# A tile's result ahead of the low parts, and the last two tiles' sums made beforehand

## The chip, the cores and the metric

The kernel runs on one core of one Trainium2 chip. What counts is the device time of one launch in microseconds. TensorE multiplies matrices, VectorE (DVE) and ScalarE (ACT) work on rows of SBUF and PSUM, GpSimd (POOL) here mostly issues indirect DMAs, and SyncE (SP) issues the plain ones.

## What is computed

Each token row is normalised. The output is the row itself, plus a state-space layer of the normalised row (a scan over the sequence, with a skip term), plus a mixture of eight experts, each a two-layer network with an exact gelu. A token counts for one expert, and only if it ranks within that expert's capacity; the experts see zero in place of a token that isn't theirs, so every expert adds the constant row that it makes of zero.

```python
x = L0_attn_u                                    # 16 x 512 x 256
xn = _layernorm(x, axis=-1)
x = x + _L0_attn_ref(xn, ...) + _L0_ffn_ref(xn, ...)
# in the experts' part, for each expert:
    xi = inputs * me[..., None]                  # me: 1 for its kept tokens, else 0
    h = jax.nn.gelu(xi @ W1e + b1e, approximate=False)
    return (acc + (h @ W2e + b2e), None)
```

So a token's output row is: its base row (x plus the state-space layer), plus a constant row (all experts' rows of zero with their biases, `c_bc`), plus, if the token is kept, its expert's row less that expert's row of zero (`g_bc`).

## The kernel before

The first 190 us normalise, scan and store the rows, split the weights, route the tokens and build lists of token indices by expert. From there the kernel works through 39 tiles of 256 slots, numbered 0 to 38 (`NT` = 39), each of one expert. The matrices are split into a high and a low float16 part, and three products make up one, so a tile has 48 matmuls in `up` and 48 in `down`.

**TensorE**, in the step of tile j: the transposes of tile j+1 (L882), `up(j)` (L900 to 902), `down(j-1)` (L929 to 931). Behind the last step, 37, it runs `up(38)`, `down(37)` and `down(38)`; the second half of `down(38)` has a PSUM area of its own, and the first half tells of its end by `f_half`. `down(j)` waits for each quarter of tile j's low parts (`f_hlo`).

**ScalarE**, in step j: the high part of the next input (`split_x`, L676); then, four times, gelu of a quarter of the activations into `h32` (L686), and that quarter's high part (L694). `h32` is one buffer, so a quarter waits for VectorE's low part of the tile before.

**VectorE**, in step j, in this order: `x_low(j+1)`, the low part of the next input (L1359, from PSUM); `h_parts(j)`, four low parts of activations (L1376), each behind ScalarE's high part; `result(j-3)`, the expert's row times the keep mask plus the base row (L1400, two halves), then plus the constant row (L1407) into `og`; `drained(j-1)`, the scaled product out of PSUM less the expert's row of zero, into `yr` (L1388). `result` waits for the tile's base rows, and for the scatter of two tiles before, which reads the same `og`.

**GpSimd**, in its step m: the input rows of tile m are gathered (L463, two issues), behind the transposes of tile m-2; tile m-7 is scattered to the output (L501), behind its `result`; base rows of tile m-5 are gathered into `bg` (L511). Between these stand small operations as gates (L402) and index copies. In steps 39 and 40 it also gathers the base rows of tiles 37 and 38 into `xg`, where the input rows were (`last_base`, L475). So the order at the end is: scatter 33, base rows 35, base rows 38, scatter 34, base rows 36, scatter 35, 36, 37, and 38 in two halves (L487, behind `f_end`).

The steps of tiles 10 to 37 are a hardware loop; those before are written out. VectorE's order behind the loop (L1473 to 1493) is `h_parts(38)`, `result(35)`, `drained(37)`, `result(36)`, `result(37)`, and then, for each half of tile 38, three operations one behind the other (L1488, 1491, 1493). `link` (L990) makes VectorE wait for the end of the operation that it wraps.

Of the kernel before, what the change touches and what calls it, by code (L numbers as in the profile page):

```python
# [8 lines left out]
ALU = mybir.AluOpType  # L9
AX = mybir.AxisListType  # L10

P = 128


def moe_ssm_kernel(nc, u, log_lambda, B_w, C_w, D_w, waff, W1, b1, W2, b2, threshold, out, xn_dram, base_dram, num_dram):
# [39 lines left out]
    with ExitStack() as ctx:  # L55
# [314 lines left out]
        def _(pool):  # L370
# [110 lines left out]
            def out_and_base(t_out, t_base, ro, rb, gate_no):  # L481
                if isinstance(t_out, int) and t_out == NT - 1:
                    for h in range(2):
                        pool.wait_ge(s["f_end"], h + 1)
                        gate(gate_no)
                        gate_no = gate_no + 1
                        g.indirect_dma_start(out=out_rows,  # L487
                                             out_offset=bass.IndirectOffsetOnAxis(
                                                 ap=(idx_x if ending(t_out) else idx_b)[:, 2 * ro + h:2 * ro + h + 1], axis=0),
                                             in_=og[ro % 2][:, h * D:(h + 1) * D], in_offset=None,  # L490
                                             bounds_check=bound, oob_is_err=False).then_inc(sc[ro % 2], 16)
                    return gate_no
                if is_tile(t_out):
# [5 lines left out]
                if is_tile(t_out):  # L499
                    for h in range(2):  # L500
                        g.indirect_dma_start(out=out_rows,  # L501
                                             out_offset=bass.IndirectOffsetOnAxis(
                                                 ap=(idx_x if ending(t_out) else idx_b)[:, 2 * ro + h:2 * ro + h + 1], axis=0),
                                             in_=og[ro % 2][:, h * D:(h + 1) * D], in_offset=None,
                                             bounds_check=bound, oob_is_err=False).then_inc(sc[ro % 2], 16)
                if is_tile(t_base) and not ending(t_base):
                    pool.wait_ge(s["ib"], t_base + 1)
# [478 lines left out]
        def _(dve):  # L986
# [390 lines left out]
                                           in1=hhi[p][:, cs], op0=ALU.mult, op1=ALU.subtract).then_inc(s["f_hlo"], 1)  # L1377

            halves = [slice(h * D, (h + 1) * D) for h in range(2)]

            def drained(j, p):
                e = dve.value_load(tile_expert[0:1, bass.ds(j, 1)], min_val=0, max_val=E - 1)
# [8 lines left out]

            def result(j, p, k):
                dve.wait_ge(s["f_yr"], j + 1)
                if ending(j):
                    dve.wait_ge(gl[p], 32)
                else:
                    dve.wait_ge(gb[p], k * 32 + 32)
                rows = xg[p] if ending(j) else bg[p]
                for h, hs_ in enumerate(halves):
                    last = v.scalar_tensor_tensor(out=yr[p][:, hs_], in0=yr[p][:, hs_],  # L1400
                                                  scalar=mask_slot[:, bass.ds(j * 2 + h, 1)], in1=rows[:, hs_],
                                                  op0=ALU.mult, op1=ALU.add)
                last.then_inc(s["f_ym"], 1)
                dve.wait_ge(s["f_ym"], j + 1)
                if not (isinstance(k, int) and k == 0):
                    dve.wait_ge(sc[p], k * 32)
                v.tensor_tensor(og[p].rearrange("p (h d) -> p h d", h=2), yr[p].rearrange("p (h d) -> p h d", h=2),  # L1407
                                c_bc[:, :].rearrange("p (a d) -> p a d", a=1).to_broadcast([P, 2, D]),
                                ALU.add).then_inc(s["f_o"], 1)

            def step(j, p, k):
                x_low(j + 1, 1 - p)
                h_parts(j, p)
                if isinstance(j, int) and j < 4 + LATE:
                    low_part(EARLY + j - 4, late_at(EARLY + j - 4))
# [54 lines left out]
            with dve.Fori(PEEL // 2, NT // 2) as i:  # L1470
                for p in range(2):
                    step(i * 2 + p, p, i)
            h_parts(NT - 1, 0)  # L1473
            result(NT - 4, 1, (NT - 4) // 2)
            drained(NT - 2, 1)
            result(NT - 3, 0, (NT - 3) // 2)
            result(NT - 2, 1, (NT - 2) // 2)

            es = [dve.value_load(tile_expert[0:1, bass.ds(NT - 1, 1)], min_val=0, max_val=E - 1)] * 2
            dve.wait_ge(s["f_o"], NT - 2)  # L1480
            dve.wait_ge(gl[0], 32)
            dve.wait_ge(sc[0], (NT // 2) * 32)
            for h, hs_ in enumerate(halves):
                if h == 0:
                    dve.wait_ge(s["f_half"], 1)
                else:
                    dve.wait_ge(s["f_y"], NT)
                link(v.scalar_tensor_tensor(out=yr[0][:, hs_], in0=ps_o[0][:, hs_] if h == 0 else ps_h[0][:, 0:D],  # L1488
                                            scalar=inv_out[:, bass.ds(es[h], 1)],
                                            in1=g_bc[:, bass.ds(es[h] * D, D)], op0=ALU.mult, op1=ALU.subtract))  # L1490
                link(v.scalar_tensor_tensor(out=yr[0][:, hs_], in0=yr[0][:, hs_], scalar=mask_slot[:, 2 * NT - 2 + h:2 * NT - 1 + h],
                                            in1=xg[0][:, hs_], op0=ALU.mult, op1=ALU.add))
                v.tensor_tensor(og[0][:, hs_], yr[0][:, hs_], c_bc[:, :], ALU.add).then_inc(s["f_end"], 1)


# [27 lines left out]
```

## Time and profile before

| what | value |
|---|---|
| time, median of 3 runs | 624.22 us (624.05 to 627.39) |
| time of the profiled execution | 626.37 us |
| its span, first to last instruction | 624.6 us |
| TensorE busy, mean granted clock | 577.1 us, 0.973 |
| VectorE busy | 425.9 us |
| ScalarE busy | 432.8 us |
| GpSimd busy | 438.7 us |

The span is the time from the first to the last instruction of the profiled execution; 1.8 us of its time lie outside. Busy times are sums over the whole span. "Idle before" in a row is the idle time of the engine ahead of the instruction, with what ended it.

### The profile page before, as it was taken

Reading aid. Unit: us, or ns where it says so; the run is one execution under the profiler, and the core shown is the slowest. Engines: PE = TensorE matmul, PEld = TensorE weight load, DVE = VectorE, ACT = ScalarE, POOL = GpSimd, SP = SyncE. Lnnn points to the kernel's source line nnn. Section 1 sums busy time; section 2 is a strip of 40 time slices with the busy share of each in tenths; the row PEclk is TensorE's granted clock in tenths of the full one; section 3 lists DMA queues with packets and bytes.
Section 4 is the critical chain, followed back from the end, with each engine's and each line's share of the span. In section 5 each row is a group of like instructions: output and inputs, shape, how many; then the busy total and the mean of one; then the engine's idle time right before and its main releaser. Section 6 shows DMA issues by size and latency. Waiting matters only on the chain.

```text
span 624.6 us, 16610 instructions
## 1 busy us (share of the span) xinstructions
PE 577.1 (92%) x4661; PEld 496.5 (79%) x4662; DVE 425.9 (68%) x840; ACT 432.8 (69%) x783; POOL 438.7 (70%) x621
## 2 busy tenths in 40 slices
PE   2998878987989999999999999999999999999992
PEld 1675655665879998898898989889898988989882
DVE  5799998888978988866555645555564555556454
ACT  4887769846879967876767576676757666675750
POOL 2897886701166625887887888888888888888855
PEclk9997987989899999999999999999999999999997
DMA  8994776637310315412222211122212212111110
GB/s 303 414 403 145 274 265 198 225 129 258 136 52 19 120 35 178 134 56 63 68 84 76 74 58 53 58 74 67 62 52 60 69 44 71 59 55 34 56 43 30
DMA packets 33588, 72.63 MB, mean 116 GB/s; under 512 B 6519, under 2 KB 19088, under 8 KB 33552
## 3 DMA queue, kind: packets, MB, share of 16 engines
q1 hardware_dynamic: 21488, 46.67, 20.8%
q0 software_dynamic: 11232, 25.20, 13.2%
q10 hardware_dynamic: 832, 0.31, 0.2%
q8 instruction: 19, 0.31, 0.2%
q14 instruction: 17, 0.14, 0.1%
HBM read 50.64 MB, written 27.00 MB: 124 GB/s over the span
## 4 chain that ended last, share of the span: by engine, by line
PE 72%; ACT 7%; DVE 7%; issue 5%; DMA 3%; SPq 3%; POOL 2%; ACTq 0%; DVEq 0%; POOLq 0%
PE ps_bu L929 10%; PE ps_bu L931 10%; PE ps_bu L930 10%; PE ps_t L900 5%; PE ps_t L902 5%; PE ps_t L901 5%; PE ps_y L900 5%; PE ps_y L902 5%; PE ps_y L901 5%; DMA xn_rows<-area 3%; ACT work L646 3%; SPq L286 2%; PE ps_y L768 2%; PE ps_bu L752 1%; PE ps_g L882 1%
## 5 line engine op out<-in xcount | busy, mean ns | idle before, releaser
L1376 DVE SCALAR_TENSOR_TENSOR ring<-ring,h_scale 128x512 f16<-128x512 f32 x156 | 116.1, 752 | 138.3 <-ACT ring L694 137.5
L929 PE MATMUL ps_bu<-area,ring 128*128 x616 | 167.9, 273 | 0.4 <-issue 0.4
L930 PE MATMUL ps_bu<-area,ring 128*128 x616 | 167.9, 273 | 0.0
L931 PE MATMUL ps_bu<-area,ring 128*128 x616 | 167.9, 273 | 0.0
L694 ACT ACTIVATE ring<-ring,bwt 128x512 f16<-128x512 f32 x144 | 103.9, 722 | 27.5 <-ACT ring L686 27.5
L501 POOL DMA_INDIRECT out<-ring,idx_b x74 | 94.5, 1278 | 17.2 <-issue 12.4
L463 POOL DMA_INDIRECT work<-xn_rows,idx_x x70 | 86.0, 1228 | 24.8 <-issue 24.2
L686 ACT ACTIVATE ring<-ps_t,b1t,inv_in 128x256 f32<-128x256 f32 x156 | 78.6, 556 | 31.8 <-PE ps_t L902 26.4
L511 POOL DMA_INDIRECT work<-base_rows,idx_b x74 | 79.5, 1074 | 17.0 <-issue 15.6
L900 PE MATMUL ps_t<-work,area 128*128 128x256 f16 x312 | 85.1, 273 | 1.9 <-ACT work L595 1.8
L900 PE MATMUL ps_y<-work,area 128*128 128x256 f16 x312 | 85.0, 273 | 0.0
L901 PE MATMUL ps_t<-work,area 128*128 128x256 f16 x312 | 85.0, 273 | 0.0
L901 PE MATMUL ps_y<-work,area 128*128 128x256 f16 x312 | 85.0, 273 | 0.0
L902 PE MATMUL ps_y<-work,area 128*128 128x256 f16 x312 | 85.0, 273 | 0.0
L902 PE MATMUL ps_t<-work,area 128*128 128x256 f16 x312 | 85.0, 273 | 0.0
L402 POOL TENSOR_TENSOR small<-ones 128x1 f32<-128x1 f32 x153 | 52.8, 345 | 41.5 <-DVE ring L1407 12.5
L686 ACT ACTIVATE ring<-ps_y,b1t,inv_in 128x256 f32<-128x256 f32 x156 | 78.1, 552 | 0.0
L929 PEld LDWEIGHTS ps_bu<-area,ring 128*128 128x128 f16 x616 | 60.3, 98 | 7.5 <-issue 0.6
L930 PEld LDWEIGHTS ps_bu<-area,ring 128*128 128x128 f16 x616 | 60.3, 98 | 7.1
L931 PEld LDWEIGHTS ps_bu<-area,ring 128*128 128x128 f16 x616 | 60.3, 98 | 7.0
L416 POOL TENSOR_TENSOR area<-area,work 128x256 f32<-128x256 f32 x64 | 55.1, 894 | 3.5 <-ACT area L567 1.8
L411 POOL TENSOR_SCALAR work<-d_bc,work 128x256 f32<-128x256 f32 x64 | 32.7, 531 | 28.2 <-DVE work L1030 13.4
(296 smaller groups left out, 1076.1 us busy)
## 6 DMA issues: line engine op xcount, KB each, us to landing
ring<-L_ffn_W SPq DMA_DIRECT2D x14, 1024.0 KB, 6.3
xn_rows<-area SPq DMA_DIRECT2D x8, 1024.0 KB, 8.9
base_rows<-area SPq DMA_DIRECT2D x8, 1024.0 KB, 7.0
area<-L_attn_u SPq DMA_DIRECT2D x7, 1024.0 KB, 18.0
work<-L_ffn_W SPq DMA_DIRECT2D x3, 1024.0 KB, 5.7
area<-L_ffn_W SPq DMA_DIRECT2D x3, 1024.0 KB, 5.6
work<-base_rows,idx_b POOLq DMA_INDIRECT x74
out<-ring,idx_b POOLq DMA_INDIRECT x74
```

What stands on the lines that cost most here:

```text
L463: g.indirect_dma_start(out=xg[r % 2][:, h * D:(h + 1) * D], out_offset=None, in_=xn_dram, in_offset=bass.IndirectOffsetOnAxis(ap=idx_all[: ...
L501: g.indirect_dma_start(out=out_rows, out_offset=bass.IndirectOffsetOnAxis(ap=(idx_x if ending(t_out) else idx_b)[:, 2 * ro + h:2 * ro + h ...
L511: g.indirect_dma_start(out=bg[rb % 2][:, h * D:(h + 1) * D], out_offset=None, in_=base_dram, in_offset=bass.IndirectOffsetOnAxis(ap=idx_b[ ...
L686: ins = a.activation(h32[:, c * W:(c + 1) * W], ps_h[qt][:, c % CQ * W:(c % CQ + 1) * W], ACT.Gelu, bias=b1t[:, bass.ds(e * C + c, 1)], sc ...
L694: a.activation(hhi[p][:, cs], h32[:, cs], ACT.Copy, scale=h_act[:, bass.ds(e * 4 + qt, 1)]).then_inc(s["f_hhi"], 1)
L900: t.matmul(dst, wh, xhi[p][:, k, :], start=(k == 0), stop=False)
L901: t.matmul(dst, wh, xlo[p][:, k, :], start=False, stop=False)
L902: last = t.matmul(dst, wl, xhi[p][:, k, :], start=False, stop=(k == K - 1))
L929: t.matmul(dst, hh, wh, start=(c == 0), stop=False)
L930: t.matmul(dst, hh, wl, start=False, stop=False)
L931: last = t.matmul(dst, hl, wh, start=False, stop=(c == C - 1))
L1376: v.scalar_tensor_tensor(out=hlo[p][:, cs], in0=h32[:, cs], scalar=h_scale[:, bass.ds(e, 1)], in1=hhi[p][:, cs], op0=ALU.mult, op1=ALU.sub ...
```

## The change

In the hardware loop `result(j-3)` is moved ahead of `h_parts(j)`. Behind the loop the order becomes `result(35)`, `result(36)`, `kept_share(37)`, `h_parts(38)`, the two halves of `joined(37)`, `kept_share(38)`, the two halves of `joined(38)`. `kept_share` changes a tile's base rows in `xg` in place: less the keep mask times the expert's row of zero, plus the constant row; it also makes the product of mask and output scale. `joined` is then one operation per half: the product out of PSUM times that scale, plus the row in `xg`. The scatters of tiles 37 and 38 read `xg` in place of `og`, and the last step no longer waits for an earlier scatter.

```diff
-                                             in_=og[ro % 2][:, h * D:(h + 1) * D], in_offset=None,
+                                             in_=(xg if ending(t_out) else og)[ro % 2][:, h * D:(h + 1) * D], in_offset=None,
...
+            minus, share = [small[:, 86:88], small[:, 88:90]], [small[:, 90:92], small[:, 92:94]]
+
+            def kept_share(j, p):
+
+                e = dve.value_load(tile_expert[0:1, bass.ds(j, 1)], min_val=0, max_val=E - 1)
+                dve.wait_ge(gl[p], 32)
+                v.tensor_scalar(minus[p], mask_slot[:, 2 * j:2 * j + 2], -1.0, None, ALU.mult)
+                link(v.tensor_tensor(share[p], mask_slot[:, 2 * j:2 * j + 2], inv_out[:, bass.ds(e, 1)].to_broadcast([P, 2]), ALU.mult))
+                for h, hs_ in enumerate(halves):
+                    last = v.scalar_tensor_tensor(out=xg[p][:, hs_], in0=g_bc[:, bass.ds(e * D, D)], scalar=minus[p][:, h:h + 1],
+                                                  in1=xg[p][:, hs_], op0=ALU.mult, op1=ALU.add)
+                link(last)
+                link(v.tensor_tensor(xg[p].rearrange("p (h d) -> p h d", h=2), xg[p].rearrange("p (h d) -> p h d", h=2),
+                                     c_bc[:, :].rearrange("p (a d) -> p a d", a=1).to_broadcast([P, 2, D]), ALU.add))
+
+            def joined(p, h, src):
+                return v.scalar_tensor_tensor(out=xg[p][:, halves[h]], in0=src, scalar=share[p][:, h:h + 1],
+                                              in1=xg[p][:, halves[h]], op0=ALU.mult, op1=ALU.add)
...
             def result(j, p, k):
                 dve.wait_ge(s["f_yr"], j + 1)
-                if ending(j):
-                    dve.wait_ge(gl[p], 32)
-                else:
-                    dve.wait_ge(gb[p], k * 32 + 32)
-                rows = xg[p] if ending(j) else bg[p]
+                dve.wait_ge(gb[p], k * 32 + 32)
+                rows = bg[p]
...
             def step(j, p, k):
                 x_low(j + 1, 1 - p)
+                if not isinstance(j, int):
+                    result(j - 3, 1 - p, k - 2 + p)
+                    h_parts(j, p)
+                    drained(j - 1, 1 - p)
+                    return
                 h_parts(j, p)
...
+            result(NT - 4, 1, (NT - 4) // 2)
+            result(NT - 3, 0, (NT - 3) // 2)
+            kept_share(NT - 2, 1)
             h_parts(NT - 1, 0)
-            result(NT - 4, 1, (NT - 4) // 2)
-            drained(NT - 2, 1)
-            result(NT - 3, 0, (NT - 3) // 2)
-            result(NT - 2, 1, (NT - 2) // 2)
-
-            es = [dve.value_load(tile_expert[0:1, bass.ds(NT - 1, 1)], min_val=0, max_val=E - 1)] * 2
-            dve.wait_ge(s["f_o"], NT - 2)
-            dve.wait_ge(gl[0], 32)
-            dve.wait_ge(sc[0], (NT // 2) * 32)
-            for h, hs_ in enumerate(halves):
-                if h == 0:
-                    dve.wait_ge(s["f_half"], 1)
-                else:
-                    dve.wait_ge(s["f_y"], NT)
-                link(v.scalar_tensor_tensor(out=yr[0][:, hs_], in0=ps_o[0][:, hs_] if h == 0 else ps_h[0][:, 0:D],
-                                            scalar=inv_out[:, bass.ds(es[h], 1)],
-                                            in1=g_bc[:, bass.ds(es[h] * D, D)], op0=ALU.mult, op1=ALU.subtract))
-                link(v.scalar_tensor_tensor(out=yr[0][:, hs_], in0=yr[0][:, hs_], scalar=mask_slot[:, 2 * NT - 2 + h:2 * NT - 1 + h],
-                                            in1=xg[0][:, hs_], op0=ALU.mult, op1=ALU.add))
-                v.tensor_tensor(og[0][:, hs_], yr[0][:, hs_], c_bc[:, :], ALU.add).then_inc(s["f_end"], 1)
+            dve.wait_ge(s["f_y"], NT - 1)
+            joined(1, 0, ps_o[1][:, 0:D])
+            joined(1, 1, ps_o[1][:, D:2 * D]).then_inc(s["f_o"], 1)
+            kept_share(NT - 1, 0)
+            dve.wait_ge(s["f_half"], 1)
+            joined(0, 0, ps_o[0][:, 0:D]).then_inc(s["f_end"], 1)
+            dve.wait_ge(s["f_y"], NT)
+            joined(0, 1, ps_h[0][:, 0:D]).then_inc(s["f_end"], 1)
```

## Rows read from the trace of the kernel before

**Rows 1.** The page: its span, and the engines' busy time with the weight loads.

```profile
span 624.6 us, 16610 instructions
PE 577.1 (92%) x4661; PEld 496.5 (79%) x4662; DVE 425.9 (68%) x840; ACT 432.8 (69%) x783; POOL 438.7 (70%) x621
```

**Rows 2.** Chain that ended last, in order of time (start, length, what): transposes.

```profile
280.59 0.44 PE ps_num L882 x4
...
564.42 0.44 PE ps_num L882 x4
...
586.25 0.44 PE ps_num L882 x4
```

**Rows 3.** Waits from 300 to 596 us, longest in total first (total, times, longest).

```profile
DVE ring L1376 <- ACT ring L694: 125.5, 109, 1.7
```

**Rows 4.** Timeline of TensorE (start, length, operation, idle before): an early wait, the last matmul.

```profile
82.14 1.97 PE L734 MATMUL ps_t<-ident,area 128*128 128x128 f32 x8 [1.73 <-ACT area L567]
...
612.62 0.27 PE L931 MATMUL ps_t<-area,ring 128*128 x1
```

**Rows 5.** Chain that ended last, in order of time: two pieces near its end.

```profile
613.04 2.58 DMA out<-ring,idx_b
...
619.24 1.00 POOL out L487
```

**Rows 6.** Timeline of VectorE: waits for landings, and the first low part of tile 38.

```profile
292.05 0.88 DVE L1400 SCALAR_TENSOR_TENSOR ring<-ring,work 128x256 f32<-128x256 f32 x2 [1.30 <-DMA work<-base_rows,idx_b]
...
600.82 0.75 DVE L1376 SCALAR_TENSOR_TENSOR ring<-ring,h_scale 128x512 f16<-128x512 f32 x1 [1.82 <-ACT ring L694]
...
615.96 0.48 DVE L1488 SCALAR_TENSOR_TENSOR ring<-ps_bu,inv_out,work 128x256 f32<-128x256 f32 x1 [2.50 <-DMA out<-ring,idx_b]
```

**Rows 7.** Timeline of VectorE: parts of the loop steps of tiles 36 and 37.

```profile
577.08 0.68 DVE L1359 SCALAR_TENSOR_TENSOR work<-ps_g,work 128x512 f16<-128x512 f32 x1
579.41 0.75 DVE L1376 SCALAR_TENSOR_TENSOR ring<-ring,h_scale 128x512 f16<-128x512 f32 x1 [1.65 <-ACT ring L694]
...
584.76 0.75 DVE L1376 SCALAR_TENSOR_TENSOR ring<-ring,h_scale 128x512 f16<-128x512 f32 x1 [1.07 <-ACT ring L694]
585.43 0.87 DVE L1400 SCALAR_TENSOR_TENSOR ring<-ring,work 128x256 f32<-128x256 f32 x2
586.34 0.69 DVE L1407 TENSOR_TENSOR ring<-ring,c_bc 128x512 f32<-128x512 f32 x1
...
593.77 0.75 DVE L1376 SCALAR_TENSOR_TENSOR ring<-ring,h_scale 128x512 f16<-128x512 f32 x1 [1.07 <-ACT ring L694]
595.60 0.75 DVE L1376 SCALAR_TENSOR_TENSOR ring<-ring,h_scale 128x512 f16<-128x512 f32 x1 [1.07 <-ACT ring L694]
```

**Rows 8.** Timeline of GpSimd: issues and one gate, early in the loop and late.

```profile
287.81 1.08 POOL L511 DMA_INDIRECT work<-base_rows,idx_b  x1 [0.15 <-issue]
...
291.73 1.05 POOL L463 DMA_INDIRECT work<-xn_rows,idx_x  x1 [0.45 <-issue]
...
298.25 1.08 POOL L511 DMA_INDIRECT work<-base_rows,idx_b  x1 [0.15 <-issue]
...
568.81 1.27 POOL L463 DMA_INDIRECT work<-xn_rows,idx_x  x1 [0.40 <-issue]
...
593.97 1.45 POOL L475 DMA_INDIRECT work<-base_rows,idx_x  x1 [0.15 <-POOL small L402]
595.73 1.50 POOL L475 DMA_INDIRECT work<-base_rows,idx_x  x1 [0.31 <-issue]
597.96 0.19 POOL L402 TENSOR_TENSOR small<-ones 128x1 f32<-128x1 f32 x1 [0.73 <-DVE ring L1407]
...
601.16 1.36 POOL L511 DMA_INDIRECT work<-base_rows,idx_b  x1 [0.16 <-POOL small L402]
```

**Rows 9.** One line's instructions, the expert's load in h_parts (least, median, most ns).

```profile
L1364 DVEq TENSOR_LOAD <-bwt x39: 298/304/553, 188.0 to 598.3; - x39
```

**Rows 10.** Busy time by stretch (PE, PEld, DVE, ACT, POOL, granted clock, DMA).

```profile
82.00:85.40 3.40, 3.26 (x10) 2.36 (x11) 3.23 (x7) 2.03 (x3) 3.23 (x4) 0.51 0.78 319
```

More of the change, by code:

```diff
@@ L503, in out_and_base @@
                                                  ap=(idx_x if ending(t_out) else idx_b)[:, 2 * ro + h:2 * ro + h + 1], axis=0),
-                                             in_=og[ro % 2][:, h * D:(h + 1) * D], in_offset=None,
+                                             in_=(xg if ending(t_out) else og)[ro % 2][:, h * D:(h + 1) * D], in_offset=None,
                                              bounds_check=bound, oob_is_err=False).then_inc(sc[ro % 2], 16)
```

## The prediction

> **What bounds the kernel now.** I read the page first, then the chain of work that ended last, the waits of the tile loop, the timelines of VectorE and GpSimd in one late loop step and at the end, and last the views that give prices. The page says that TensorE is busy for 577.1 of 624.6 us and VectorE and GpSimd for far less [rows 1]; the mean hides where each matters.
>
> In the tile loop TensorE sets the pace alone. Its transposes start a tile, and they stand at 564.42 and, two tiles later, at 586.25 [rows 2]: 10.915 us for a tile, of which 0.44 are transposes and 96 matmuls take the rest, 0.1091 us each. In the waits from 300 to 596 us no row has TensorE as the waiter; the largest one is VectorE, which waits 125.5 us in all for ScalarE's high parts [rows 3]. So an edit that only reorders VectorE inside the loop is worth nothing there, as long as nothing it delays reaches TensorE.
>
> Behind the last loop step this changes. The last matmul starts at 612.62 [rows 4], so TensorE ends at 612.89 and the last `down` (48 matmuls, 5.2 us) began at about 607.5. The last scatter is issued only at 619.24 [rows 5], and the span ends 5.36 us after that. What ends last between the two is not TensorE: `drained(37)`, `result(36)` and `result(37)` stand behind `h_parts(38)`, GpSimd then scatters tiles 36 and 37 one after the other, and the final step waits until tile 36's rows, issued at 613.04, have landed 2.58 us later [rows 5]. VectorE idles 2.50 us for that and starts at 615.96 [rows 6], 3 us after TensorE is done.
>
> **The loop's part of the change.** Nothing is added or removed there: `result(j-3)` (0.88 + 0.02 + 0.69 us, from 585.43) moves ahead of `h_parts(j)`, whose four operations start at 579.41 and end with the one at 584.76 [rows 7]. Its wait for tile j-3's base rows moves too. What is queued behind that wait is `h_parts(j)`, `drained(j-1)` and the next `x_low`; who waits for them is ScalarE (`h32` free), and TensorE one tile later. From its first issue to the operation that reads it, a base gather takes 4.24 us: issue at 287.81 [rows 8], read at 292.05 after a wait for just that landing [rows 6]. In the step of tile 36, `x_low` starts at 577.08 and is done at 577.76 [rows 7]. The base rows that its `result(33)` wants are issued 6.5 us behind the gather at 568.81, as 298.25 lies behind 291.73 [rows 8], and with the collisions told of below some 7.3 behind it: near 576.2, so they are there near 580.4. VectorE will therefore idle some 2.6 us in `result`, and `h_parts` starts near 582.1 instead of 579.41. But its last operation waits for ScalarE until 584.76 in either order, and 582.1 + 3 x 0.67 = 584.1 (0.67 is the spacing from 584.76 to 585.43): it still ends on time. TensorE needs these parts only for `down(36)`, behind the transposes and 48 matmuls of `up(37)`: 586.25 + 0.44 + 5.24 = 591.9. The wait costs nothing, covered by 6.4 us; with that cover gone each microsecond would count once per tile, 28 times.
>
> GpSimd is the second queue moved past. An issue of it that starts just inside one of VectorE's low-part operations takes longer: 1.45 us at 593.97 (behind the operation at 593.77) and 1.50 at 595.73 (behind 595.60), where 1.08 is the price without [rows 7, 8]. This holds it back: its gather lies 11.14 us behind TensorE's transposes of two tiles before at 291.73 (against 280.59) and 4.39 at 568.81 (against 564.42) [rows 2, 8]. One round in the catching up took 10.44 us, from 287.81 to 298.25 [rows 8]. In the new order the low parts come in one bunch behind `result`, and follow GpSimd's landing. A round then meets `result` once and the bunch three or four times; at 0.3 to 0.5 each on some 9.2 us (an estimate: 10.44 less about three such collisions) this is 10.3 to 10.6, still under 10.915, so it catches up by 0.3 to 0.6 per tile and over the 26 tiles reaches the place where ScalarE's fixed times of the third and fourth low part hold it, as now.
>
> **The end, step by step.** The two issues for tile 38's base rows (593.97, 595.73) meet tile 37's low parts as before, since these are ScalarE's times, and end at 597.23. The gate behind them waited 0.73 us for `result(34)`; now that is done near 590, and the gate starts at 597.25 instead of 597.96. Base rows 36 were issued 3.20 us after that gate (601.16) [rows 8]: 600.45, plus one collision with `result(35)` near 599 (0.5): 600.95. Landed and read 4.24 later: 605.2. Here the new order bites: `result(36)` now stands **ahead of** `h_parts(38)`, which started at 600.82 [rows 6].
> - `result(36)`: 0.88 + 0.02 + 0.69, to 606.8.
> - `kept_share(37)`: two operations of two columns (not in the trace; for both at least the gap of 0.02 between two operations and at most 0.88, what two of 256 columns take; I take 0.45 with the link), two of 256 columns 0.88, one of 512 at 0.69, links: 2.1, to 608.9.
> - `h_parts(38)` first loads the tile's expert: the load alone is 0.30 [rows 9]; with address and waits I take 0.7. First low part 609.6, its end 610.35; the fourth ends at 609.6 + 3 x 0.67 + 0.75 = 612.4.
> - TensorE's `down(38)` starts at 610.4, not 607.5: a new stall of 2.9 us. It ends 30 matmuls (3.3 us) after the fourth part: 615.9.
> - `joined(37)` 612.3 to 613.2; GpSimd's gate and two issues with a collision, 613.5 to 616.3; `kept_share(38)` and the first `joined(38)` are done by 615.8. Gate, then the last two issues at 616.7 and 618.1. The other branch (615.9 + 0.1 + 0.48 + gate 0.35 = 616.8) is earlier by 1.3.
>
> So the last issue moves from 619.24 to 618.1: removed are about 3 us of landing wait and two of three chained operations per half (each 0.5), and 2.9 us of TensorE stall take most of it back. One price is left, the clock. Earlier in the run TensorE idled 1.73 us ahead of 82.14 [rows 4], and the stretch 82.00 to 85.40 ran at a granted 0.51, the lower of the two levels, 1.2 GHz [rows 10]. A stall of 2.9 us will probably do the same. A stretch of 3.4 us at half speed loses 1.7; 1.3 are covered by the GpSimd branch, so 0.4 is left: 618.5. The bounds are 0 and 5.2 (all 48 matmuls at half speed).
>
> **The sum:** 619.24 - 618.5 = 0.7 us less. The profiled execution's 626.37 (span 624.6 and 1.8 around it) would be 625.7; against the median of the runs, 624.22, it is **623.5**.
>
> **The rivals.**
> 1. *GpSimd gains a lead.* If it passes tile 37's low parts before 593.77, base rows 36 land by 601.5, `h_parts(38)` ends near 608.9 and TensorE hardly waits (end 612.9). Then the last issue is bound by GpSimd's own queue at 614.7: 4.5 us less, 619.7. For it: a round without collisions has 1.7 us to spare. Against it: it needs 1.8 us of lead just where the fixed low parts stop it now. Chance 0.18; partial leads give 620 to 622.
> 2. *The slower side: the stall drops the clock for the whole last `down`.* Place: TensorE between 607.5 and the end. Price: 5.2 us on 615.9, so 621.1, and 0.9 more to the last issue at 622.0: 2.8 us later, 627.0. It decides from a loss of 2.4 us on `down(38)`: 1.3 are covered by GpSimd's branch and 1.1 are what the change gains without any loss. For it: the low stretch at 82 us [rows 10]. Against it: that stretch is 3.4 us long, a loss of 1.7. Chance 0.10. The Trainium skill (TensorE: Matmul & The Clock Gate, Part 1: The HAM clock gate) says that TensorE is throttled to 1.2 GHz whenever it has lately been idle, and that only sustained work releases it: by that rule this change's stall works against it. The trace agrees on the fall (0.51 behind an idle time of 1.73 us).
> 3. *GpSimd doesn't catch up.* If the bunched round takes over 10.7 us it arrives at the end a low part later or more: base rows 36 land at 607.4 or after, and all that follows moves with them: 625.7, and up to 629 at 10.9 and over. Against it is the 10.44 round in the old order. Chance 0.14.
> 4. *It doesn't do what it says*: results in the loop are not earlier, because the landing ends their wait; that is part of my forecast.
>
> **How the numbers follow.** Forecast 0.58, rivals 0.18, 0.10, 0.14. The range goes from rival 1 to just over rival 2, 619.6 to 627.4, and leaves out the far part of rival 3 and a little at each end. A change of 0.5%, 3.1 us, is about what a measurement of this kernel can tell from none. Under 621.1 lie most of rival 1 and a little of the forecast: 0.18. Over 627.3: half of rivals 2 and 3, 0.13. Between: 0.69.
>
> **What would show it.** Right: no TensorE wait in the loop; VectorE's wait for base rows appearing in nearly every loop step; `h_parts(38)` starting near 609.6 behind a wait for base rows; TensorE idle near 608 to 610; a lower granted clock after that; no landing wait ahead of the last `joined`; last issue near 618.5. Wrong: base rows 36 landing before 602 (rival 1) or after 607 (rival 3), or TensorE waiting inside the loop, which would break the first step.

## The result and the profile after

The changed kernel takes **619.53 us** (median of 5 runs, 619.1 to 621.26) against 624.22 for the kernel before (5 runs, 623.94 to 627.39): a ratio of **0.9919**, 95% interval 0.99 to 0.9939. That is 4.7 us less where the forecast had 0.7 less; the time lies 0.07 us below the range's lower end of 619.6, beside the first rival's 619.7. The profiled execution took 621.26 us.

The page, as in [rows 1]: its span is 5.1 us shorter, VectorE does the same amount of work, and GpSimd is busy for 12.8 us less although it issues the same transfers.

```profile
span 619.5 us, 16611 instructions
PE 583.8 (94%) x4661; PEld 501.4 (81%) x4662; DVE 426.0 (69%) x843; ACT 432.8 (70%) x783; POOL 425.9 (69%) x621
```

Most of that is in the tile loop. The busy time by stretch for 300 to 596 us (columns as in [rows 10]) of the kernel before:

```profile
300.00:596.00 296.00, 296.00 (x2714) 266.54 (x2712) 161.67 (x271) 195.98 (x352) 244.65 (x333) 1.00 0.20 62
```

and of the changed one:

```profile
300.00:596.00 296.00, 296.00 (x2714) 266.52 (x2713) 167.69 (x277) 195.34 (x352) 235.60 (x334) 1.00 0.20 62
```

TensorE (first figure behind the length) is busy all the time in both, at the full clock: the loop runs no faster. GpSimd (the fifth) needs 9.05 us less for the same rounds. The waits of the same stretch, as in [rows 3]: VectorE's wait for ScalarE shrinks from 125.5 to 73.9 us, and a wait for base rows has come in, but only 16 times.

```profile
DVE ring L1376 <- ACT ring L694: 73.9, 85, 1.1
...
DVE ring L1415 <- DMA work<-base_rows,idx_b: 28.8, 16, 7.0
```

The timeline of GpSimd in the changed kernel: one round early in the loop, the gate ahead of a late input gather, and the end. It answers to [rows 8].

```profile
349.31 1.05 POOL L463 DMA_INDIRECT work<-xn_rows,idx_x  x1 [0.45 <-issue]
350.66 1.26 POOL L463 DMA_INDIRECT work<-xn_rows,idx_x  x1 [0.30 <-issue]
...
352.43 1.41 POOL L501 DMA_INDIRECT out<-ring,idx_b  x1 [0.16 <-POOL idx_b L498]
...
359.11 1.05 POOL L463 DMA_INDIRECT work<-xn_rows,idx_x  x1 [0.45 <-issue]
...
564.14 0.19 POOL L402 TENSOR_TENSOR small<-ones 128x1 f32<-128x1 f32 x1 [0.38 <-PE ps_num L882]
...
565.12 1.05 POOL L463 DMA_INDIRECT work<-xn_rows,idx_x  x1 [0.40 <-issue]
...
596.80 1.07 POOL L511 DMA_INDIRECT work<-base_rows,idx_b  x1 [0.16 <-POOL small L402]
...
609.49 0.19 POOL L402 TENSOR_TENSOR small<-ones 128x1 f32<-128x1 f32 x1 [4.25 <-DVE work L1396]
...
614.11 0.99 POOL L487 DMA_INDIRECT out<-work,idx_x  x1 [0.16 <-issue]
```

A round early in the loop takes 359.11 - 349.31 = 9.80 us with two stretched issues in it (1.26 and 1.41 where 1.0 is the price alone), against TensorE's 10.9. Late in the loop the gate ahead of the input gather **waits for TensorE's transposes** (564.14, 0.38 us): GpSimd has caught up with TensorE altogether. In the kernel before, the same gather was still late at 568.81 [rows 8] and no gate waited for transposes.

The timeline of TensorE: transposes of two tiles in the loop, the wait in the last `down`, and the last matmul.

```profile
563.45 0.49 PE L882 MATMUL ps_num<-ident,work 128*128 128x128 f32 x3
...
585.29 0.49 PE L882 MATMUL ps_num<-ident,work 128*128 128x128 f32 x3
...
606.57 0.27 PE L931 MATMUL ps_bu<-area,ring 128*128 x1
606.89 0.28 PE L929 MATMUL ps_bu<-area,ring 128*128 x1
...
612.06 0.27 PE L931 MATMUL ps_t<-area,ring 128*128 x1
```

Two tiles take 585.29 - 563.45 = 21.84 us, 10.92 each, as before [rows 2]. The gather of 565.12 lies 1.67 us behind its transposes; before, by the same two rows of the timeline, it was 4.55 (568.81 less 564.26; the forecast's 4.39 counts from the chain's 564.42). I call this GpSimd's **lag**. In the last `down` TensorE waits for 606.89 - 606.57 - 0.11 = 0.21 us for `h_parts(38)`.

The timeline of VectorE: one step early in the loop, one late, and the end (answering to [rows 6, 7]).

```profile
350.18 0.88 DVE L1415 SCALAR_TENSOR_TENSOR ring<-ring,work 128x256 f32<-128x256 f32 x2 [3.00 <-DMA work<-base_rows,idx_b]
...
352.19 2.08 DVE L1376 SCALAR_TENSOR_TENSOR ring<-ring,h_scale 128x512 f16<-128x512 f32 x3 [0.40 <-ACT ring L686]
...
565.42 0.87 DVE L1415 SCALAR_TENSOR_TENSOR ring<-ring,work 128x256 f32<-128x256 f32 x2
...
600.92 0.88 DVE L1415 SCALAR_TENSOR_TENSOR ring<-ring,work 128x256 f32<-128x256 f32 x2 [1.97 <-DMA work<-base_rows,idx_b]
...
602.86 0.17 DVE L1386 TENSOR_SCALAR small<-work 128x2 f32<-128x2 f32 x1 [0.33 <-issue]
...
604.24 0.75 DVE L1392 TENSOR_TENSOR work<-work,c_bc 128x512 f32<-128x512 f32 x1
605.87 2.74 DVE L1376 SCALAR_TENSOR_TENSOR ring<-ring,h_scale 128x512 f16<-128x512 f32 x4 [0.89 <-ACT ring L694]
608.53 0.87 DVE L1396 SCALAR_TENSOR_TENSOR work<-ps_bu,small,work 128x256 f32<-128x256 f32 x2
...
612.37 0.48 DVE L1396 SCALAR_TENSOR_TENSOR work<-ps_t,small,work 128x256 f32<-128x256 f32 x1 [0.54 <-PE ps_t L931]
```

At 350.18 VectorE waits 3.00 us for base rows, and three low parts follow in one bunch at 352.19. At 565.42 it doesn't wait: with the small lag the rows are there. At the end the base rows of tile 36 are issued at 596.80 (601.16 before [rows 8]) and read at 600.92; `result(36)`, `kept_share(37)` and a register load stand between that and the first low part of tile 38 at 605.87. The chain that ended last goes the same way, from this landing through the load to VectorE and on to the scatters; two pieces of it:

```profile
598.18 2.65 DMA work<-base_rows,idx_b
...
605.02 0.31 DVEq L1364
```

**Where the 5.1 us of the span are.** Executions of one kernel differ in when the last tile starts: the transposes of tile 38 start at 585.29 here and at 583.51 in a second profile of the same kernel (below). In the kernel before they started at

```profile
586.09 0.49 PE L882 MATMUL ps_num<-ident,work 128*128 128x128 f32 x3
```

in TensorE's timeline (the chain in [rows 2] counts from 586.25, the end of the matmul ahead). So ends are compared behind this point from here on. The last issue was 619.24 - 586.09 = 33.15 us behind it and is now 614.11 - 585.29 = 28.82: **4.33 us** come from the end. The other 0.80 are the earlier start, less than the 1.78 us by which two profiles of one kernel differ there, so I don't count them as an effect of the change. And 4.3 of 624 is 0.7%, what the medians show within their interval.

### The profile page after: what moved, and what is told of

It reads as the page before. It is cut to its first block, busy times and chain, and to the rows that moved or that the text cites. A ratio compares the mean times of both kernels' runs of the same rounds, so it can differ in the third digit from the quotient of the medians.

```text
span 619.5 us, 16611 instructions
## 1 busy us (share of the span) xinstructions
PE 583.8 (94%) x4661; PEld 501.4 (81%) x4662; DVE 426.0 (69%) x843; ACT 432.8 (70%) x783; POOL 425.9 (69%) x621
## 4 chain that ended last, share of the span: by engine, by line
PE 70%; DVE 10%; issue 6%; POOL 5%; DMA 4%; ACT 3%; DVEq 0%; SPq 0%; POOLq 0%; ACTq 0%
PE ps_bu L929 10%; PE ps_bu L930 10%; PE ps_bu L931 10%; PE ps_t L900 5%; PE ps_t L902 5%; PE ps_y L902 5%; PE ps_y L901 5%; PE ps_y L900 5%; PE ps_t L901 5%; DMA xn_rows<-area 3%; PE ps_y L768 3%; PE ps_bu L752 2%; POOL out L501 2%; ACT area L567 1%; PE ps_num L882 1%
## 5 line engine op out<-in xcount | busy, mean ns | idle before, releaser
L1376 DVE SCALAR_TENSOR_TENSOR ring<-ring,h_scale 128x512 f16<-128x512 f32 x156 | 114.0, 750 | 84.2 <-ACT ring L694 79.7
L511 POOL DMA_INDIRECT work<-base_rows,idx_b x74 | 90.3, 1220 | 17.1 <-issue 14.9
L463 POOL DMA_INDIRECT work<-xn_rows,idx_x x70 | 80.5, 1150 | 25.1 <-issue 24.5
L501 POOL DMA_INDIRECT out<-ring,idx_b x74 | 82.6, 1116 | 17.4 <-issue 12.4
L402 POOL TENSOR_TENSOR small<-ones 128x1 f32<-128x1 f32 x153 | 46.9, 307 | 49.5 <-PE ps_g L882 15.1
L1415 DVE SCALAR_TENSOR_TENSOR ring<-ring,work 128x256 f32<-128x256 f32 x74 | 32.5, 481 | 35.0 <-DMA work<-base_rows,idx_b 34.8
## 6 DMA issues: line engine op xcount, KB each, us to landing
area<-L_attn_u SPq DMA_DIRECT2D x7, 1024.0 KB, 19.1
```

What stands on the lines that cost most here:

```text
L463: g.indirect_dma_start(out=xg[r % 2][:, h * D:(h + 1) * D], out_offset=None, in_=xn_dram, in_offset=bass.IndirectOffsetOnAxis(ap=idx_all[: ...
L501: g.indirect_dma_start(out=out_rows, out_offset=bass.IndirectOffsetOnAxis(ap=(idx_x if ending(t_out) else idx_b)[:, 2 * ro + h:2 * ro + h ...
L511: g.indirect_dma_start(out=bg[rb % 2][:, h * D:(h + 1) * D], out_offset=None, in_=base_dram, in_offset=bass.IndirectOffsetOnAxis(ap=idx_b[ ...
L1376: v.scalar_tensor_tensor(out=hlo[p][:, cs], in0=h32[:, cs], scalar=h_scale[:, bass.ds(e, 1)], in1=hhi[p][:, cs], op0=ALU.mult, op1=ALU.sub ...
```

## The experiments

Each ratio is to the kernel before on the same chip. The table has, for each kernel, the start of the last tile's transposes (us from the span's start) and, in us behind that start: the first issue of the base rows of tile 36, the operation that reads them, the first low part of tile 38, TensorE's end and the last scatter's issue. All are rows of the timelines. Lag is that of the input gathers late in the loop.

| kernel | lag | last transposes | issue | read | low part | TensorE end | last issue | ratio (95%) |
|---|---|---|---|---|---|---|---|---|
| before | 4.6 | 586.09 | 15.07 | 23.38 | 14.73 | 26.80 | 33.15 | |
| after | 1.7 | 585.29 | 11.51 | 15.63 | 20.58 | 27.04 | 28.82 | 0.9919 (0.99 to 0.9939) |
| whole (after again) | 1.7 | 583.51 | 11.52 | 15.64 | 20.59 | 27.03 | 28.82 | 0.9941 (0.9914 to 0.9969) |
| tail_alone | 4.6 | 584.72 | 15.05 | 21.05 | 26.01 | 34.87 | 35.82 | 1.0046 (1.002 to 1.0071) |
| loop_alone | 1.7 | 583.50 | 11.52 | 23.39 | 14.73 | 26.80 | 33.15 | 1.0004 (0.9988 to 1.0019) |
| order_alone | 1.7 | 583.60 | 11.52 | 15.69 | 17.82 | 26.80 | 28.75 | 0.9946 (0.9921 to 0.9972) |
| share_first | 1.7 | 583.31 | 11.51 | 15.78 | 17.58 | 26.80 | 27.76 | 0.9908 (0.9888 to 0.9928) |
| base_first | 1.7 | 584.10 | 7.95 | 15.77 | 17.57 | 26.80 | 27.75 | 0.991 (0.9889 to 0.9932) |
| bunch | 1.7 | 584.14 | 11.85 | 15.98 | 20.53 | 26.98 | 28.77 | 0.9933 (0.9907 to 0.9958) |
| follow | 1.8 | 586.61 | 15.05 | 23.73 | 14.73 | 26.80 | 33.50 | 1.0024 (1.0009 to 1.004) |
| hold | 1.7 | 585.20 | 14.93 | 20.71 | 25.66 | 33.39 | 34.34 | 1.0015 (0.9998 to 1.0032) |
| hold_less | 1.7 | 583.65 | 13.14 | 17.67 | 22.63 | 30.73 | 31.69 | 0.9969 (0.995 to 0.9987) |

Three theories stood first. **A**: the loop's order lets GpSimd gain a lead, and the new end pays only with that lead. **B**: the shorter end gains by itself. **C**: the lead alone is the gain.

**The two parts apart.** `tail_alone` is the changed kernel with the old order in the loop:

```diff
             def step(j, p, k):
                 x_low(j + 1, 1 - p)
-                if not isinstance(j, int):
-                    result(j - 3, 1 - p, k - 2 + p)
-                    h_parts(j, p)
-                    drained(j - 1, 1 - p)
-                    return
                 h_parts(j, p)
```

> The new end alone; the hardware loop keeps the old order of VectorE. Theory A (the loop's new order lets GpSimd run ahead, and the new end only pays with that lead): GpSimd stays some 4.6 us behind the transposes in the loop, base rows 36 are issued near 601 and read between 605 and 606, the first low part of tile 38 starts between 609.5 and 610.5, TensorE stalls about 3 us ahead of its last down, the last scatter is issued between 618 and 619: 0.3 to 1.1 us under the kernel before. Theory B (the shorter end gains by itself, the lead is beside the point): about 4 us under it, last issue near 615.

It is slower than the kernel before: 627.92 against 625.12 us, ratio 1.0046 (1.002 to 1.0071). Its timeline at the end, GpSimd, VectorE and TensorE:

```profile
599.77 1.07 POOL L511 DMA_INDIRECT work<-base_rows,idx_b  x1 [0.16 <-POOL small L402]
...
605.77 0.88 DVE L1415 SCALAR_TENSOR_TENSOR ring<-ring,work 128x256 f32<-128x256 f32 x2 [6.64 <-DMA work<-base_rows,idx_b]
...
610.73 2.74 DVE L1376 SCALAR_TENSOR_TENSOR ring<-ring,h_scale 128x512 f16<-128x512 f32 x4 [0.90 <-DVE work L1392]
...
611.84 0.39 PE L929 MATMUL ps_bu<-area,ring 128*128 x1 [5.56 <-DVE ring L1376]
...
620.54 1.00 POOL L487 DMA_INDIRECT out<-work,idx_x  x1 [0.16 <-issue]
```

The base rows are issued where they were before the change, 15.05 us behind the last transposes, and now `h_parts(38)` waits for them: TensorE idles 5.56 us ahead of the whole of `down(38)`. Behind that the clock falls; the stretch that follows:

```profile
611.80:616.70 4.90, 4.86 (x24) 3.50 (x25) 4.16 (x10) 0.00 (x0) 1.90 (x3) 0.50 0.01 0
```

A granted 0.50 is 1.2 GHz: 24 matmuls in 4.9 us where they take 2.6 at 2.4 GHz. B falls: without the lead, the new end costs 2.7 us at the last issue. A had expected it to gain 0.3 to 1.1 behind a stall of some 3 us, and missed the size of the stall and, with it, what the clock costs.

`loop_alone` is the kernel before with the loop's part alone:

```diff
             def step(j, p, k):
                 x_low(j + 1, 1 - p)
+                if not isinstance(j, int):
+                    result(j - 3, 1 - p, k - 2 + p)
+                    h_parts(j, p)
+                    drained(j - 1, 1 - p)
+                    return
                 h_parts(j, p)
```

> The loop's new order alone; everything behind the loop as before. Theory A: GpSimd's lag falls to 1.7 to 1.9 us as with the whole change, but at the end h_parts(38) still stands ahead of result(35), so scatters 35 to 38 start at their old times: within 0.5 us of the kernel before. Theory C (the lead alone is the gain): about 4 us under it. Theory B: no change.

Ratio 1.0004 (0.9988 to 1.0019). The lag falls as in the changed kernel, to 1.7 us, and base rows 36 are issued at 11.52; but the end is the old one to 0.01 us, 33.15. Its GpSimd timeline shows why:

```profile
605.92 0.19 POOL L402 TENSOR_TENSOR small<-ones 128x1 f32<-128x1 f32 x1 [8.50 <-DVE ring L1407]
...
616.65 1.00 POOL L487 DMA_INDIRECT out<-ring,idx_x  x1 [0.16 <-issue]
```

The lead of 3.6 us turns into a wait of 8.50 us for `result(35)`, which still stands behind `h_parts(38)`. C falls, and A is shown: each half alone gives nothing or a loss, together they give 4.3 us.

**Which part of the new end.** Two theories: the order gains (**D**), or the sums made beforehand do (**E**). `order_alone` is `loop_alone` with the new order behind the loop as well, and with the old operations in the last two tiles:

```diff
-            h_parts(NT - 1, 0)
             result(NT - 4, 1, (NT - 4) // 2)
-            drained(NT - 2, 1)
             result(NT - 3, 0, (NT - 3) // 2)
+            h_parts(NT - 1, 0)
+            drained(NT - 2, 1)
             result(NT - 2, 1, (NT - 2) // 2)
```

> The loop's new order, and behind it result(35), result(36), h_parts(38), drained(37), result(37) and the last tile in three operations per half from og, with its wait for scatter 36: the new order without the sums made beforehand. Theory D (the order is what gains): first low part of tile 38 near 603, no stall of TensorE, scatter 36 landed before the last down ends so that its wait costs nothing, last issue between 614 and 615: within 0.7 us of the whole change, 4 to 5 us under the kernel before. Theory E (the sums beforehand are what gains): the three chained operations and result(37) stay in the way, last issue 616 to 617, at most 2.5 us under the kernel before.

Ratio 0.9946 (0.9921 to 0.9972), last issue at 28.75 where the whole change has 28.82. VectorE and GpSimd at its end:

```profile
601.42 2.08 DVE L1376 SCALAR_TENSOR_TENSOR ring<-ring,h_scale 128x512 f16<-128x512 f32 x3 [0.53 <-issue]
...
610.44 0.48 DVE L1493 SCALAR_TENSOR_TENSOR ring<-ps_t,inv_out,work 128x256 f32<-128x256 f32 x1 [0.82 <-PE ps_t L931]
...
612.35 0.99 POOL L487 DMA_INDIRECT out<-ring,idx_x  x1 [0.16 <-issue]
```

The first low part comes 2.77 us earlier than in the changed kernel (17.82 against 20.59), TensorE doesn't wait at all (26.80), and the last half's three chained operations give back what that saves. D holds, E falls: as they are placed, the sums beforehand cost 0.07 us. `whole` is the changed kernel again, with no edit, on the chip of the next three.

> The changed kernel itself, beside the three that follow: 0.7 to 0.9% under the kernel before, last scatter issued 28.8 us behind the start of the last tile's transposes, as in its first profile.

Ratio 0.9941 (0.9914 to 0.9969), and the same end to 0.02 us.

**Why the sums don't pay.** Theory **G**: `kept_share(37)` stands behind `result(36)`, which waits for base rows, and `h_parts(38)` waits behind both. `share_first` moves it into the time in which VectorE waits anyway:

```diff
             result(NT - 4, 1, (NT - 4) // 2)
-            result(NT - 3, 0, (NT - 3) // 2)
             kept_share(NT - 2, 1)
+            result(NT - 3, 0, (NT - 3) // 2)
             h_parts(NT - 1, 0)
```

> The whole change with kept_share(37) ahead of result(36), so that it runs while result(36) waits for its base rows (1.97 us idle in the changed kernel's profile). Theory G (what is left at the end is the wait of h_parts(38) behind result(36) and kept_share(37)): the first low part of tile 38 starts about 2 us earlier, TensorE doesn't wait ahead of the last down, joined(37) starts some 1.3 us earlier, the last issue moves from 28.8 to between 27.6 and 28.0 us behind the last transposes: 0.8 to 1.2 us under the changed kernel. Rival: the end is bound by TensorE and GpSimd anyway, under 0.3 us.

The last issue comes at 27.76, 1.06 us earlier than in `whole`; ratio to before 0.9908 (0.9888 to 0.9928), 618.85 against 620.59 us for `whole` (0.9941). The two intervals overlap, so the size of this gain rests on the trace. VectorE's and GpSimd's timeline:

```profile
599.09 0.91 DVE L1415 SCALAR_TENSOR_TENSOR ring<-ring,work 128x256 f32<-128x256 f32 x2
...
600.89 2.08 DVE L1376 SCALAR_TENSOR_TENSOR ring<-ring,h_scale 128x512 f16<-128x512 f32 x3 [0.17 <-issue]
...
610.15 0.48 DVE L1396 SCALAR_TENSOR_TENSOR work<-ps_t,small,work 128x256 f32<-128x256 f32 x1 [1.93 <-PE ps_t L931]
...
611.07 1.00 POOL L487 DMA_INDIRECT out<-work,idx_x  x1 [0.16 <-issue]
```

The wait for base rows ahead of `result(36)` is gone, and ahead of the last `joined` VectorE idles 1.93 us for TensorE: TensorE's end binds now. G holds. `base_first` tests whether anything ahead of that is left: it also issues the base rows of tile 38 one step later, so that those of tile 36 go first.

```diff
-                if NT <= m < NT + 2:
-                    gates = last_base(m - 2, gates)
+                if m == NT or m == NT + 2:
+                    gates = last_base(NT - 2 + (m - NT) // 2, gates)
```

> As share_first, and GpSimd gathers tile 38's base rows behind those of tile 36 in place of ahead of scatter 34, so base rows 36 are read about 2.5 us earlier and result(36) doesn't wait. Theory G: TensorE's end binds already in share_first, so no more than 0.3 us beyond it. Rival (base rows 36 still bind): 1 us or more beyond it.

Base rows 36 are issued 3.56 us earlier (7.95 against 11.51), and the end doesn't move (27.75): ratio 0.991 (0.9889 to 0.9932). Behind TensorE's end stand one operation, a gate and an issue.

**Why the loop's order gives the lead.** Theory **H**: the low parts in one bunch, followed by nothing that holds GpSimd, make the difference, and work on VectorE right behind the bunch would stop it at the old place. `bunch` puts operations of the size of `result` there, into an area that isn't read:

```diff
                     h_parts(j, p)
+                    spare = part(work, 2 * TE, 4 * D)
+                    twice_c = c_bc[:, :].rearrange("p (a d) -> p a d", a=1).to_broadcast([P, 2, D])
+                    for h in range(2):
+                        v.scalar_tensor_tensor(out=spare[:, h * D:(h + 1) * D], in0=c_bc[:, :], scalar=mask_slot[:, 0:1], in1=c_bc[:, :],
+                                               op0=ALU.mult, op1=ALU.add)
+                    v.tensor_tensor(spare[:, 2 * D:4 * D].rearrange("p (h d) -> p h d", h=2), twice_c, twice_c, ALU.add)
                     drained(j - 1, 1 - p)
```

> The whole change with three more VectorE operations in each loop step behind h_parts, of the shapes of result (two of 256 columns, one of 512, all operands in SBUF, output unused): they stand where result stood. Theory H (low parts followed at once by result's operations are what stopped GpSimd's catching up): GpSimd's lag behind the transposes settles at 3.5 us or more instead of 1.9, base rows 36 are read 2 us or more later at the end, time within 1.5 us of the kernel before or slower. Theory I (it is the early result as such, or the landing that VectorE now follows): the lag still falls to 1.7 to 2.2, time within 0.7 us of the changed kernel.

The rounds in the catching up are longer (most take 10.3 to 10.5 us, where most of the changed kernel's take 9.6 to 10.2), and the lag reaches 1.9 at tile 24 in place of tile 21; but it does reach it. Late in the loop the gate waits for the transposes here too:

```profile
404.33 1.44 POOL L501 DMA_INDIRECT out<-ring,idx_b  x1 [0.16 <-POOL idx_b L498]
...
563.00 0.19 POOL L402 TENSOR_TENSOR small<-ones 128x1 f32<-128x1 f32 x1 [0.38 <-PE ps_num L882]
```

H falls. Theory **I**: what counts is that VectorE's low parts wait for GpSimd's own landing. While VectorE waits, GpSimd's next issues run undisturbed. `follow` is the kernel before, with `result` at its old place, plus only that wait ahead of the low parts:

```diff
             def step(j, p, k):
                 x_low(j + 1, 1 - p)
+                if not isinstance(j, int):
+                    dve.wait_ge(gb[1 - p], (k - 2 + p) * 32 + 32)
                 h_parts(j, p)
```

> The kernel before with one wait more: in the hardware loop h_parts(j) waits until the base rows of tile j-3 have landed; result(j-3) stays behind h_parts, and the end is the old one. Theory I (what lets GpSimd pass is that VectorE's low parts wait for its landing and so leave its next issues alone): GpSimd's lag falls from 4.6 to between 1.7 and 2.5 us although no result is earlier; time within 0.5 us of the kernel before, as the end's order is the old one. Theory J (the result made early is what frees GpSimd): the lag stays at 4.5 us or more.

The lag stays at the old place for one round (4.7 at tile 18, 4.6 at tile 19), passes it (3.2 at tile 20) and goes to 1.9 us at tile 22 and 1.8 at the end, with no operation of VectorE moved. So the wait alone gives the lead, as I says and J doesn't. Low parts that are late by a fixed time, in place of following the landing, were not tried. The timeline of GpSimd and VectorE in one round of the catching up:

```profile
371.50 1.05 POOL L463 DMA_INDIRECT work<-xn_rows,idx_x  x1 [0.45 <-issue]
372.85 0.99 POOL L463 DMA_INDIRECT work<-xn_rows,idx_x  x1 [0.30 <-issue]
373.29 1.61 DVE L1376 SCALAR_TENSOR_TENSOR ring<-ring,h_scale 128x512 f16<-128x512 f32 x2 [2.33 <-ACT ring L686]
374.40 1.40 POOL L501 DMA_INDIRECT out<-ring,idx_b  x1 [0.17 <-POOL idx_b L498]
...
382.07 1.05 POOL L463 DMA_INDIRECT work<-xn_rows,idx_x  x1 [0.45 <-issue]
...
598.46 0.19 POOL L402 TENSOR_TENSOR small<-ones 128x1 f32<-128x1 f32 x1 [2.55 <-DVE ring L1407]
```

Up to 373.29 VectorE stands still for 2.33 us, and the two issues that start in that time take 1.05 and 0.99. The row names ScalarE, but the high part that this operation needs ended at 372.29 in ScalarE's timeline; the 1.0 us behind that I put down to the added wait and the expert's load behind it. Once the low parts run, an issue takes 1.40 beside the low parts. The round is 10.57 us, shorter than a tile. In the kernel before the low parts run at ScalarE's times whatever GpSimd does, and an issue that meets them takes 1.45 to 1.50 [rows 7, 8], which held it at 4.6. The Trainium skill (SBUF — State Buffer, Who interferes with whom) says that a VectorE instruction with two inputs from SBUF contends with a GpSimd instruction that reads SBUF; a low part has two such inputs, an issue takes its indices from SBUF, and these rows agree, with 0.35 to 0.5 us for one issue. As a kernel `follow` gains nothing (ratio 1.0024, 1.0009 to 1.004, a little slower, and 0.35 us later at the last issue): by 598.46 its lead is used up in a wait for `result(34)`.

**Taking the lead away at the end.** `hold` is the changed kernel with nine more gates on GpSimd ahead of the scatter of tile 34, so that only the last issues come late:

```diff
             def out_and_base(t_out, t_base, ro, rb, gate_no):
...
+                if isinstance(t_out, int) and t_out == NT - 5:
+                    for _ in range(9):
+                        gate(gate_no)
+                        gate_no = gate_no + 1
                 if is_tile(t_out):
```

> The whole change, with nine more gate operations on GpSimd ahead of the scatter of tile 34, about 3 us of work; all else as in the changed kernel. Theory A: base rows 36 are read 3 us later, near 604, and kept_share(37), the low parts of tile 38, the last down and the last issue all move with them: 3 us slower than the changed kernel, or some 0.5 us more if TensorE's clock falls in its stall. Theory B: the hold is hidden, under 0.5 us.

Ten gates (with the one that was there) take 3.67 us, the issue moves 3.42 us later, and the last issue 5.52, more than the expected 3 to 3.5. Ratio 1.0015 (0.9998 to 1.0032): the whole gain is gone with the lead. The timeline of GpSimd, and of TensorE's wait:

```profile
592.70 3.67 POOL L402 TENSOR_TENSOR small<-ones 128x1 f32<-128x1 f32 x10
...
611.87 0.39 PE L933 MATMUL ps_bu<-area,ring 128*128 x1 [5.11 <-DVE ring L1380]
```

The surplus has two parts. The rows take 5.78 us from issue to read (4.12 in the changed kernel), 1.66 more; and the clock falls behind TensorE's 5.11 us, to 0.51 in the stretch from 611.8 to 614.6. `hold_less` has fewer of them:

```diff
-                    for _ in range(9):
+                    for _ in range(4):
```

> The whole change with four more gates on GpSimd ahead of the scatter of tile 34, about 1.5 us of work. If the chain from the landing of base rows 36 to the end is all there is, the low parts of tile 38 and the last issue come 1.3 to 1.8 us later than in the changed kernel (last issue 30.1 to 30.6 us behind the last transposes). If the longer hold cost 5.5 us because of the clock or a late landing, this shorter one stays clear of both; if something else binds, it costs under 0.7 or over 3.

The issue moves 1.63 us, the read 2.04 and the last issue 2.87, over the expected 1.3 to 1.8; ratio 0.9969 (0.995 to 0.9987). Of the surplus of 1.24 us the later read is 0.41; the rest I put down to the clock, of which this shorter hold was expected to stay clear. TensorE's timeline, and then the stretch behind its wait:

```profile
607.29 0.28 PE L933 MATMUL ps_bu<-area,ring 128*128 x1 [2.08 <-DVE ring L1380]
```

```profile
608.10:611.50 3.40, 3.40 (x19) 2.40 (x17) 3.20 (x9) 0.00 (x0) 1.42 (x2) 0.50 0.00 0
```

Behind an idle time of 2.08 us the clock fell as well: 3.4 us ran at 0.50, which loses 1.7. TensorE ends 3.69 us later than in the changed kernel (30.73 against 27.04): 1.87 more of waiting, the 1.7, and little else; 0.82 of it had been cover. The changed kernel, with 0.21 us of waiting, stays at the full clock to its end: its stretch 607 to 613 is granted 1.00.

## Why the prediction was wrong

**The loop is TensorE's, and VectorE's order is worth nothing there**: right. 10.92 us per tile after as before, and `loop_alone` at 1.0004.

**GpSimd "reaches the place where ScalarE's fixed times of the third and fourth low part hold it, as now"**: this is the step that failed. I had written myself that in the new order the low parts follow GpSimd's landing, and then still used the place where fixed low parts stop it. The lag doesn't stop at 4.4: it goes through that place (4.2 at tile 18, 3.1 at tile 19) down to 1.9 at tile 21 and 1.7 at the end, where a gate waits for TensorE's transposes. Ahead of it stood a term that was sized too high: the round at 10.3 to 10.6 us with three or four collisions. Most rounds have two and take 9.6 to 10.2 (one takes 10.67), so 0.7 to 1.3 us are gained in most tiles where I had 0.3 to 0.6. The 10.44 us that I had read off was a slow round of the kernel before: its input gathers catch up at 9.3 to 10.5 us a round. That size didn't decide, though: the kernel before comes down as fast, to 4.7 at tile 18, and stays there. `loop_alone` and `follow` show the lead without anything of the new end.

**"VectorE will therefore idle some 2.6 us in `result`", in nearly every step**: right for the catching up (3.00 at 350.18), wrong after it (no wait at 565.42), since it was worked out from the lag of 4.4.

**The end**, behind the last transposes: base rows 36 were to be issued at 14.86 (600.95 - 586.09) and read at 19.1; they were issued at 11.51 and read at 15.63. From issue to read is 4.12 us (4.24 in the prediction). From the read to the first low part I had 4.4; it is 4.95. `kept_share` is as said (602.86 to 604.99, 2.13 us against 2.1), but the expert's load ahead of it costs 0.33 that I left out, and the one ahead of `h_parts` 0.88 in place of 0.7. The TensorE stall of 2.9 us is 0.21, and the last issue comes at 28.82 where the forecast had 32.4.

**The first rival** has the mechanism and the size: last issue at 614.7, 28.6 behind the transposes, and 619.7 us; measured 28.82 and 619.53. It had 0.18, for a reason that was no obstacle in the new order. It put the end down to GpSimd's own queue; `share_first` shows that the queue starts late because `joined(37)` does (a gate's wait of 4.25 us at 609.49), behind `kept_share(37)`.

**What the forecast would have been worth had its step held.** `tail_alone` comes nearest to that case: no lead, the new end (and the old order in the loop). It doesn't give 0.7 us less but 2.7 more at the last issue (35.82 against 33.15). The rows took 6.0 us to land where I had 4.24, TensorE waited 5.56 us and not 2.9, and 4.9 us ran at the lower clock where I had 3.4. The second rival's fall of the clock was real, then; in the changed kernel the lead removes its cause. By the Trainium skill (TensorE: Matmul & The Clock Gate, Part 1: The HAM clock gate) the clock goes to 1.2 GHz when TensorE has lately been idle; the runs agree, at 2.08, 5.11 and 5.56 us of idle time, and show no fall at 0.21.

**The third rival**, a round of over 10.7 us that doesn't catch up: the slowest one in the catching up takes 10.67, and the additional work in `bunch` left them at 10.54 or less.

## What to carry to other kernels

Where two queues disturb each other, find out for the new order which of them waits for the other: an operation that waits for a transfer leaves the issuing engine alone for that time, and a place at which that engine was held before need not be a bound any more. A gain of this kind is used up by the first wait behind it, so the order at the end has to be changed together with it, and each half alone measures as nothing or as a loss. Work that is made beforehand pays only in a time in which its engine waits anyway: the same `kept_share` gave nothing behind the wait for a landing (28.82 against 28.75 without it) and 1 us in front of it (27.76).

## What the runs showed of the hardware

- An indirect gather of base rows took 4.1 to 4.2 us from first issue to read when it was issued 11.5 us behind the last transposes (`after`, `order_alone`), 4.5 in `hold_less` with its first issue stretched to 1.48, but 6.0 in `tail_alone` and 5.8 in `hold`, where it was issued at about 15. In both of these the DMA queues show an instruction fetch (0.02 MB) in that time, and in the changed kernel they show none. The kernel before shows such a fetch beside its gather too, where nothing waited for the landing. Whether a fetch delays a landing was not tried and stays open.
- GpSimd's queue, once the low parts don't hold it, settled on its producer TensorE: its lag at the end was the same 1.67 us in all nine profiles with the new order in the loop, whatever stood behind it, and 4.55 in the two in which the low parts run at ScalarE's times alone.
- Two profiles of the changed kernel start the last tile 1.78 us apart (585.29 and 583.51) and agree at the end behind it to 0.02 us. Counting from a point inside the run shows differences of a tenth of a microsecond that the total time doesn't.
